# A fused token mixer and expert layer on one core: row buffers asked for singly over residual blocks, the last routing one expert tile sooner, and the first two token tiles reordered

### Which function is being tuned?

```python
n = layernorm(x)
q, k, v = split(rms_norm(n) @ w_qkv.T, 3);  q = rms_norm(q);  k = rms_norm(k)
w = exp(k)
y = sigmoid(q) * cumsum(w * v) / (cumsum(w) + 1e-6)          # along the sequence
u, g = split(y @ w_swiglu.T, 2)
x1 = x + n + (u * silu(g)) @ w_out.T
f = layernorm(x1)
logits = f @ router_weight.T + router_bias
e1, e2 = top_k(logits, 2)                                    # of 8 experts
out = x1 + f + (f @ W[e1] + b[e1]) + (f @ W[e2] + b[e2])
```

### What was edited?

It has three parts.

1. **Row buffers.** Each of the gathers 7, 8 and 9 now waits only for the residual rows that lie under its own buffer: 62, 63 and 64 tiles of `x1`. `gather(7)` goes with `gather(6)` into the last token tile, `gather(8)` ahead of `scatter(0)`, `gather(9)` right behind `x2n(63)`. The four `place` that stood between `x2n(63)` and `scatter(2)` are dealt out behind `scatter(2)` (three) and `scatter(3)` (one).
2. **Last routing.** `pe_lg(63)` stands before `mm(5)` instead of behind it, `pe_lt(63)` behind `mm(5)` instead of behind `mm(6)`, VectorE starts the last block after `ya(5)` instead of before `xb(6)`, and `RM_J`, `TT_J`, `IT_J` and `NEAR` are one less.
3. **First two tiles.** VectorE takes the low part of slot 1 from GpSimd; `scan_w(0)`, `kv(0)`, `xl(1)` come right behind the weights, both remaining `stat` behind them, and the low part of slot 4 behind `y_chain(0)`. TensorE does `pe_w(0)` between the products V and Q of tile 0, and the transposes of exp(-q) of tile 0 behind K of tile 1. ScalarE splits slot 2 behind `expk(0)`, does `xh(1)` ahead of `expq(0)` and `yh(0)` ahead of `expk(1)`; GpSimd does `yl(0)` ahead of `rms(1, 0)`.

```diff
@@ -208,7 +208,7 @@
         RM_I = [BLK * b + BLK - 1 + 7 for b in range(NB - 1)]
         RM_I[EB] -= 1
         TT_I, IT_I = RM_I[EB] + 3, RM_I[EB] + 4
-        RM_J, TT_J, IT_J = 8, 12, 16
+        RM_J, TT_J, IT_J = 7, 11, 15
         NEAR = IT_J + 1
 
 
@@ -439,8 +439,8 @@
                         p.wait_ge(dx1st[t % 2], nth(t, 2))
                 if J == 2:
                     p.wait_ge(s["ua"], NU)
-                if J == 7:
-                    p.wait_ge(s["x1"], T)
+                if 7 <= J < NXG:
+                    p.wait_ge(s["x1"], T + J - NXG + 1)
                 if J == EARLY:
                     p.wait_ge(s["rt"], ids_made[1])
                     for t in (T - 2, T - 1):
@@ -463,17 +463,20 @@
 
             p.wait_ge(s["setup"], SETUP)
             pool_x(0)
-            split_lo(1)
-            pool_x(1)
             sent = 0
             for i in range(T):
+                if i == 1:
+                    yl(0)
                 rms(i, 0)
-                if i:
+                if i > 1:
                     yl(i - 1)
                 rms(i, 1)
                 if i == 0:
+                    pool_x(1)
                     split_lo(3)
-                if i + 2 < T:
+                if i == 1:
+                    pool_x(2)
+                if 0 < i < T - 2:
                     pool_x(i + 2)
                 if i == 1:
                     split_lo(5)
@@ -494,21 +497,20 @@
                 if i == TT_I:
                     read_ids(0)
                 if i >= Z - 3:
-                    for J in range(2 * (i - Z + 3), min(2 * (i - Z + 3) + 2, 7)):
-                        gather(J)
+                    gather(2 * (i - Z + 3))
+                    gather(2 * (i - Z + 3) + 1)
             yl(Z)
             x2n(Z - 1)
+            gather(8)
             scatter(0)
             scatter(1)
             x2n(Z)
-            while sent < BLK * (NB - 1):
-                place(sent)
-                sent += 1
-            asked_ids, asked = False, 7
+            gather(9)
+            asked_ids, asked = False, NXG
             for J in range(3, NJ):
                 scatter(J - 1)
                 for _ in range(3):
-                    if sent < T and J > RM_J:
+                    if sent < (T if J > RM_J else BLK * (NB - 1)):
                         place(sent)
                         sent += 1
                 if sent == T and J > TT_J and not asked_ids:
@@ -625,17 +627,22 @@
             xh(0)
             split_hi(0)
             split_hi(1)
-            split_hi(2)
             for i in range(T):
                 if i >= 2:
                     hh(i - 2)
                 sq(i, 0)
+                if i == 1:
+                    yh(0)
                 expk(i)
-                if i:
+                if i > 1:
                     yh(i - 1)
+                elif i == 0:
+                    split_hi(2)
                 sq(i, 1)
+                if i == 0:
+                    xh(1)
                 expq(i)
-                if i + 1 < T:
+                if 0 < i < Z:
                     xh(i + 1)
                 if i == 0:
                     split_hi(3)
@@ -1137,12 +1144,9 @@
             for c in (0, 1, 2):
                 for k in range(4):
                     center(c, k)
-                    if c != 1 and k:
+                    if k:
                         split_lo(c, k - 1)
-                if c != 1:
-                    split_lo(c, 3)
-                else:
-                    stat(1)
+                split_lo(c, 3)
             routing = [iter(())]
             held = [False]
 
@@ -1163,6 +1167,16 @@
                     side(m)
                     y_chain(i - 1)
                     side(m)
+                if i == 0:
+                    scan_w(0)
+                    kv(0)
+                    xl(1)
+                    stat(1)
+                    stat(2)
+                    continue
+                if i == 1:
+                    for k in range(4):
+                        split_lo(4, k)
                 if i == 2:
                     v.wait_ge(s["lo5"], 4)
                     v.memset(X1R[0][:, 514:ROW], 0.0)
@@ -1195,15 +1209,10 @@
                         held[0] = False
                         side(2)
                     side(m)
-                if i:
-                    gate(i - 1)
+                gate(i - 1)
                 scan_w(i)
-                if i:
-                    hc(i - 1)
+                hc(i - 1)
                 side(6 if i in RM_I else m)
-                if i == 0:
-                    for k in range(4):
-                        split_lo(4, k)
                 if i == 2:
                     v.wait_ge(s["wrh"], 1)
                     v.tensor_tensor(wrr[:, :, E:2 * E], wrs[:, :, :], wrf[:, :, 0:E],
@@ -1239,15 +1248,17 @@
                 if J == 4:
                     x2l(Z)
                     lg(Z - 1)
-                if J == 6:
+                if J in (RM_J + 1, TT_J + 1, IT_J, IT_J + 1):
+                    held[0] = False
+                if J > 5:
+                    side(9)
+                xb(J)
+                ya(J)
+                if J == 5:
                     lg(Z)
                     routing[0] = last_block()
                     held[0] = False
-                if J in (RM_J + 1, TT_J + 1, IT_J, IT_J + 1):
-                    held[0] = False
-                side(9)
-                xb(J)
-                ya(J)
+                    side(9)
             assert done[0] == ids_made[1], (done[0], ids_made)
 
 
@@ -1283,6 +1294,10 @@
                     token_mm(bank, slot, fr(0)[0], fr(1)[0], i == 0).then_inc(s[label], 1)
                     if i == 0 and slot == 0:
                         column_mean(2)
+                    if i == 0 and slot == 1:
+                        pe_w(0)
+                    if i == 1 and slot == 0:
+                        pe_q(0)
 
             def pe_w(i):
                 pe.wait_ge(s["expk"], i + 1)
@@ -1290,9 +1305,11 @@
                     pe.wait_ge(dconst[0], 16)
                 transposes(pK, WT).then_inc(s["TW"], 1)
 
-            def tr(i):
+            def pe_kv(i):
                 pe.wait_ge(s["kv"], i + 1)
                 transposes(pV, KVT).then_inc(s["TKV"], 1)
+
+            def pe_q(i):
                 pe.wait_ge(s["expq"], i + 1)
                 transposes(pQ, EQT).then_inc(s["TQ"], 1)
 
@@ -1424,7 +1441,7 @@
                     pe_r(i - 3)
                 if i:
                     gm(i - 1)
-                pe_w(i)
+                    pe_w(i)
                 if i >= 4:
                     pe_lt(i - 4)
                 if i in RM_I:
@@ -1439,7 +1456,9 @@
                     gt(0)
                 if i >= 3:
                     pe_lg(i - 3)
-                tr(i)
+                pe_kv(i)
+                if i:
+                    pe_q(i)
             pe_h(Z - 1)
             gt(1)
             mm(0)
@@ -1463,13 +1482,13 @@
             for J in range(4, NJ):
                 if J + 1 < NJ:
                     gt(J + 1)
+                if J == 5:
+                    pe_lg(Z)
                 mm(J)
                 if J == 4:
                     pe_r(Z)
                     pe_lt(Z - 1)
                 if J == 5:
-                    pe_lg(Z)
-                if J == 6:
                     pe_lt(Z)
                 if J == RM_J:
                     ranks(NB - 1)
```

### Where does the old version spend its time?

The page is one execution under the profiler, slowest core; times in us unless marked ns, Lnnn a source line. Parts: engine busy times, 40 slices in busy tenths (PEclk is TensorE's granted clock), DMA queues, the critical chain, the costliest instruction groups (busy, mean ns, idle before and its releaser), DMA issues. The chain is left out here.

```text
span 1641.2 us, 27356 instructions
## 1 busy us (share of the span) xinstructions
PE 1578.9 (96%) x7986; PEld 1292.6 (79%) x7986; DVE 1211.3 (74%) x2432; ACT 568.2 (35%) x1088; POOL 976.9 (60%) x1257
## 2 busy tenths in 40 slices
PE   7999999999999999999999999989999958989998
PEld 4788888888888888888888888768888746878886
DVE  6777778777887777778777877898877646555665
ACT  4333333333333333333333333323333222333342
POOL 4446566576567566656675576557553355765663
PEclk9999999999999999999999999999999989999999
DMA  7122333334333333333433333333423398599985
GB/s 246 36 92 90 117 117 122 127 116 165 125 128 117 116 142 117 116 116 123 142 137 127 131 140 124 117 128 118 154 98 124 97 328 267 183 372 369 332 305 183
DMA packets 135386, 258.56 MB, mean 158 GB/s; under 512 B 18519, under 2 KB 19297, under 8 KB 135242
## 3 DMA queue, kind: packets, MB, share of 16 engines
q1 hardware_dynamic: 118442, 222.62, 39.2%
q0 software_dynamic: 16800, 34.21, 6.1%
HBM read 316.28 MB, written 101.11 MB: 254 GB/s over the span
## 5 line engine op out<-in xcount | busy, mean ns | idle before, releaser
L758 DVE RECIPROCAL B<-B 128x512 f32<-128x512 f32 x64 | 214.6, 3353 | 2.2
L385 POOL TENSOR_TENSOR F<-B,F 128x512 fp32r<-128x512 f32 x64 | 82.4, 1288 | 133.4 <-ACT F L579 133.4
L456 POOL DMA_INDIRECT out_dram<-B,tab x91 | 95.5, 1049 | 103.2 <-DVE B L835 77.6
L371 POOL TENSOR_SCALAR sa<-ss,hinv,ep 128x1 f32<-128x1 f32 x128 | 43.9, 343 | 186.2 <-ACT B L557 185.7
L411 POOL TENSOR_TENSOR B<-B 128x512 f32<-128x512 f32 x112 | 143.4, 1303 | 0.0
L416 POOL TENSOR_TENSOR R<-B,R 128x512 fp32r<-128x512 f32 x112 | 142.1, 1290 | 0.0
L365 POOL TENSOR_SCALAR B<-B,nm,r 128x512 f32<-128x512 f32 x64 | 49.2, 769 | 109.5 <-DVE B L786 109.1
L1273 PE MATMUL pK<-R,F 128*128 128x512 f32 x256 | 107.2, 419 | 1.5 <-DVE B L732 1.5
L1273 PE MATMUL pU<-R,F 128*128 128x512 f32 x256 | 106.4, 416 | 0.0
L1273 PE MATMUL pG<-R,F 128*128 128x512 f32 x256 | 106.3, 415 | 0.0
L1273 PE MATMUL pV<-R,F 128*128 128x512 f32 x256 | 101.2, 395 | 3.0 <-DVE B L732 3.0
(11 more groups left out here) (249 smaller groups left out, 4528.3 us busy)
## 6 DMA issues: line engine op xcount, KB each, us to landing
R<-pair_weights SPq DMA_DIRECT2D x91, 2048.0 KB
pair_weights<-R SPq DMA_DIRECT2D x112, 512.0 KB, 3.9
B<-in_wm SPq DMA_DIRECT2D x112, 256.0 KB, 3.2
B<-pair_biases SPq DMA_DIRECT2D x91, 256.0 KB
x_scratch<-B SPq DMA_DIRECT2D x64, 264.0 KB, 2.1
B<-in_x SPq DMA_DIRECT2D x64, 256.0 KB, 3.6
B<-in_xt SPq DMA_DIRECT2D x32, 256.0 KB, 3.8
XTB<-in_xt SPq DMA_DIRECT2D x32, 256.0 KB, 3.7
```

The source lines that it names most:

```text
L371: p.tensor_scalar(sa[:, r, j:j + 1], ss[:, r, j:j + 1], hinv[:, 0:1], ep[:, r:r + 1], ALU.mult, ALU.add).then_inc(s[f"ra{j}"], 1)
L385: p.tensor_tensor(fr(3)[0], DD, fr(2)[1], ALU.subtract).then_inc(s["yl"], 1)
L456: p.indirect_dma_start(od, bass.IndirectOffsetOnAxis(ap=idx[:, J:J + 1], axis=0), YO[J % 3], None, bounds_check=T * 128 - 1, oob_is_err=Fa ...
L758: v.reciprocal(DD, DD).then_inc(s["rec"], 1)
```

### How long did it take before?

| | |
|---|---|
| median of 3 runs | 1642.28 us (1640.11 to 1644.5) |
| the profiled execution | 1643.26 us, span 1641.2 us |
| mean granted TensorE clock | 0.986 |
| TensorE busy | 1578.9 us (96%) |
| VectorE busy | 1211.3 us (74%) |
| GpSimd busy | 976.9 us (60%) |
| ScalarE busy | 568.2 us (35%) |

### What was expected?

TensorE, busy 96%, could gain only from idle time and lower-clock matmuls, chiefly an 11.4 us wait at tile 7. 12.8 + 2.0 = 14.8 us off 1643.26 gave 1628.5 profiled, median 1628; own range 1624 to 1633, 8 in 10: 1619 to 1637.

### What happened to the run time?

The edit saved 0.75% of the run time.

| | before | changed |
|---|---|---|
| median of 6 runs | 1641.89 us (1638.34 to 1644.66) | 1629.76 us (1626.56 to 1632.66) |
| the profiled execution | 1643.26 us, span 1641.2 us | 1629.92 us, span 1627.8 us |

The ratio is 0.9925, 95% interval 0.9907 to 0.9943: faster by 12 us, and by more than the 0.3% that this kernel's measurement can tell. The forecast was 1628, its own range 1624 to 1633.

A forecast was written before the change was run, and what follows sets the result against it.

The forecast's parts named there:

- Row buffers: Transposes of expert tile 7: `gather(7)` lands before it is needed, so `gt(7)` at about 1321.9 instead of 1333.5.
- What is late next: `ya(6)` on VectorE waits for `scatter(3)`, landing at 1334.5; marks of the last routing ready at about 1336.7.
- The 512 B rule: Transfers below 512 B do a read-modify-write, so the 4 B descriptors would fill the slow stretch at 1320; not used.
- The hole: Stretch from 1320 where transfers hardly move: DMA engines 0.65 busy at 56 GB/s until 1325, 410 GB/s only at 1330 to 1335.
- Marks to tile 20: Last routing: 46.2 us from marks to `gt(20)`, set by row buffer 20 at 1383.4, 11.7 us sooner than before.
- It does not bind by 3 us: Transfers before tile 19: 20.2 MB at 410 GB/s end at 1381, just ahead of tile 19 at 1384.
- Transfers bind: Rival, chance 0.18: tile 19 waits for its matrix, the two parts give 4 to 9 us, 1633 to 1637.
- Half-clock excess at tile 19: Tile 19 took 5.5 us, part at half clock; 1.1 us counted as gone, bounds 0 and 2.3.
- First two tiles: Start of the kernel: y(0) 3.7 us earlier, less later `rms(1, 0)` and a clock fall; 2.0 us taken.
- Tile 42: TensorE's wait for weights and bias there moves with the rest and stays 4.5 us.
- Slower: Rival, chance 0.06: output landings in tiles 6 to 19 reach 14.5 us, the kernel ends 5 us later, 1647.
- Nothing is won: Rival, chance 0.08: the wait only moves, output buffers pace tiles 6 to 19 by landings, 1638 to 1644.

The follow-up runs named there:

- place_early: The changed kernel with four placements moved from behind `scatter(2)` and `scatter(3)` into the last token tile: 1627.95 us, ratio 0.9904 to the kernel before.
- place_late: The changed kernel with the same four placements moved behind tile 7, with the last eight: 1641.42 us in one execution.
- two_less: The changed kernel without the fetches of the pair matrices and biases of tiles 17 and 19: 1632.72 us in one execution.
- yl_behind: The changed kernel with `yl(0)` behind `rms(1, 0)` on GpSimd, as in the kernel before: ratio 0.9912 to the kernel before.
- no_fifteen: The changed kernel without the fetch of the pair matrix and bias of expert tile 15 alone: 1627.77 us in one execution.

### Why the prediction held, step by step

- **Row buffers: right.** `gt(7)` was forecast at 1321.9 and came at 1323.32, without a wait.
- **What is late next: right, by its mechanism and its size.** `ya(6)` was to wait for `scatter(3)` until 1334.5 (about 2 sooner with the first tiles) and ran at 1333.22. The marks were forecast at 1336.7 less 2, so 1334.7; they came at 1335.29, behind `mm(7)`.
- **The 512 B rule: I kept the row, and the row did not say what I took from it.** The hole did repeat, milder (187 and 297 GB/s for 56 and 239), and I had named no cause. The Trainium skill's rule (DMA: Bandwidth & Descriptors, Specifications) named one, and `place_early` and `place_late` agree with the effect that it leads to: 406 and 403 GB/s without the 4 B writes, and engines 1.09 busy at 126 GB/s where they went. No run here shows whether a read-modify-write is the reason, or whether fewer and larger writes would cost less. By the profiles the price of the hole was 3.0 us at the marks and 2.0 at tile 21.
- **Marks to tile 20: the term that failed.** "The same chain" was to give 46.2 us, and 0.5 more for transfers that are not quiet; it took 49.6. Copying the interval of the kernel before took for granted that everything in it moves along. The work does: the list is asked for 28.9 us behind the marks in both kernels. The transfers don't: before, the last matrix had been asked for 8.1 us ahead of that read (1371.25 for 1379.36), and now it is asked for 4.4 us behind it (1368.57 for 1364.15). The list landed after 8.8 us instead of 6.3 and was in VectorE's hands 2.5 us later behind the marks; row buffer 20 landed after 6.0 us instead of 3.4, and with a wait of 0.20 us for a matrix that cost TensorE 0.95 us more. These are the 3.4 us over 46.2. `two_less`, without the fetches of tiles 17 and 19, has landings of 6.9 us and of at most 3.6, so these fetches are what lengthened them, as far as one execution shows. They were not seen to be worth time there, because the matrix of tile 15 bound: before, it had been asked for 1.0 us ahead of the marks (1349.48), now 10.1 us behind them (1345.43).
- **"It does not bind by 3 us": wrong by its rate.** The sum of 20.2 MB at 410 GB/s gave the eight late placements 4 us. The windows from 1345 to 1365 carry 284, 297, 239 and 208 GB/s, mean 257. At 405 the same 5.1 MB would take 12.7 us instead of 20, so 7.3 us were lost, 3 more than allowed, and they fall on a matrix that is needed at 1368.4, not on the last one. The trace of before would have told: its own four windows behind such placements (288, 380, 232 and 293 GB/s) lost 5.3 us by the same sum. That the eight placements of 1340 to 1355 are what slows this stretch is argued from `place_early` and `place_late`, in which the slow windows moved with four others, and from the like stretch of before; taking the eight themselves away wasn't tried. The wait for the matrix of tile 15 was 1.15 us in one profile and 4.23 in the other. A wait for weights between tiles 9 and 19 was the sign that I had named for *Transfers bind*. So that rival was partly right, at a price of 1 to 4 us, where it took the gain of the two parts from 12.8 down to 4 to 9.
- **Half-clock excess at tile 19, 1.1 us: about right.** Tile 20 to 21 took 3.7 us (1384.91 to 1388.61) for 5.5 before, so 1.8 us, within the bounds 0 to 2.3.
- **First two tiles: mechanism right, size too large.** y(0) ended at 39.2, 5.6 us sooner than 44.83 and not 3.7; `yl(0)` followed it by 0.75 us as before (39.97, after 1.29 us of waiting for ScalarE), and G of tile 0 waited 1.66 us for it. `pe_h(0)` was forecast near 54 and came at 52.85, 3.5 us sooner. The clock then fell as feared: nine matmuls by 0.2 us, 1.8 us, and `pe_h(1)` at 73.47 kept 1.2 of the 3.5 (74.70 before). The term was 2.0. The Trainium skill's rule on who contends for SBUF (SBUF — State Buffer, Who interferes with whom) bears on the row here: `yl(0)` beside the split took 1.58 instead of 1.29 us. The row agrees with it in direction; the 2.5 us that I had worked out at worst did not come. `yl_behind` shows which of my terms was the dear one: with `rms(1, 0)` in front again the 4.1 us wait and the fall of the clock are gone, and `pe_h(1)` is 5.0 us sooner. The forecast had named both, but had put them at 1.7 us.
- **Tile 42: forecast to stay at 4.5 us; it fell** to 2.57 there and 1.02 at tile 47, 0.9 us less in sum.
- **Two of the rivals' prices.** By its own figures *Slower* ends 84 - 77 = 7 us later and not 5, so 1649, and *Nothing is won* ends at 1393 instead of 1399, so nearer 1636 than 1638. Neither place was reached.

Together: tile 21 came 12.0 us sooner for 14.8 forecast (2.9 short by the interval, 0.6 by the marks, where the first tiles' 0.8 lies, less 0.7 won between tiles 20 and 21). With 0.9 us from tiles 42 and 47 and 0.4 from smaller places, the profiled executions differ by 13.3 us. The medians differ by 12.1. The forecast of 1628 stood 1.8 us off, and part of that closeness is luck: tile 20 came 3.5 us later than forecast (1384.91 for 1383.4 less 2.0, also outside the 1380 to 1384 named as a sign of being right), and 2.0 us that were not in the sum (0.7, 0.9 and 0.4) made up for over half of it. The wait for the matrix of tile 15 alone differs by 3 us between two profiles of this kernel.

### What carries over to other kernels?

When a chain of work is brought forward, its old length holds only if everything that it meets comes forward too: list for each transfer inside the interval when it is asked for against the start of the chain, before and after. Many tiny writes among large loads are paid by the loads; place them where no load is awaited, whatever their own few bytes. Two gains that are each too small to tell alone (earlier work, faster transfers) can be clear when made together, so test them as a pair before dropping either. And when an edit leaves the time as it was, look at the landings too: another wait may hide what was won.

### What did the runs show that was not expected?

- One placement is 128 writes of 4 B, 512 B in all. Four of them, between 1315.99 and 1325, cost the transfers (406 - 187) x 5 + (403 - 297) x 5 us x GB/s = 1.6 MB not moved, or 4 us of all sixteen engines, with their busy share still at 0.94 and 0.99. A full busy share does not say that bytes move.
- The same split of weights on VectorE took 1.25 us a piece beside GpSimd's own split, 3.55 / 4 = 0.89 beside `yl(0)` and then `rms`, and 2.48 / 4 = 0.62 in `yl_behind`, where `rms(1, 0)` with its 128x1 operands ran beside it; that `rms` took 1.83 us at first there.
- A start that is 4.7 us sooner gave 1.8 us at tile 21 with the placements in their place, and together with their move 6.6 us, in one profile each.
- Two profiles of one kernel differ by 2.7 us at tile 20 through one wait for a matrix (1.15 and 4.23 us): a single profile could not have told the edits here apart by 2 us. `two_less` and `no_fifteen`, one execution each, are worth what their waits and landings show, not what their totals do.
